# The negated row maxima of the attention scores: turned in a tile of their own and added to the turned q by VectorE, in place of turning q a second time

**Profiler page.** One profiled execution on the slowest core, in us unless ns is written; L12 is line 12 of the kernel. 1 busy time (PEld: TensorE's weight loads), 2 busy tenths in 40 slices (PEclk: granted clock), 3 DMA queues, 4 the chain that ended last, 5 costly groups with the idle time before them and its releaser, 6 DMA issues.

```text
span 805.7 us, 12547 instructions
## 1 busy us (share of the span) xinstructions
PE 584.3 (73%) x4390; PEld 458.3 (57%) x4391; DVE 342.9 (43%) x882; ACT 212.7 (26%) x364; POOL 176.0 (22%) x175
## 2 busy tenths in 40 slices
PE   1588688679997650699999960079999752999940
PEld 1267678546775540478777840047776641787730
DVE  2545566535764440134333323346665351332311
ACT  2001111104553400234444410024443200444400
POOL 2032343300111068000000018612231043000034
PEclk9988887859998555599999985569999655999985
DMA  9999111061000012011111102297000001111113
GB/s 222 243 287 230 43 43 43 0 201 36 2 2 2 1 36 52 23 37 38 35 34 39 34 26 51 65 216 227 2 2 2 1 21 36 34 38 35 34 29 78
DMA packets 50405, 51.97 MB, mean 64 GB/s; under 512 B 11987, under 2 KB 42952, under 8 KB 50368
## 3 DMA queue, kind: packets, MB, share of 16 engines
q1 hardware_dynamic: 40386, 40.73, 19.6%
q0 software_dynamic: 8448, 5.59, 3.1%
q10 hardware_dynamic: 1536, 5.16, 2.2%
HBM read 39.24 MB, written 12.09 MB: 64 GB/s over the span
## 4 chain that ended last, share of the span: by engine, by line
PE 65%; POOL 12%; DMA 8%; DVE 7%; issue 6%; ACT 1%; SPq 1%; POOLq 0%; DVEq 0%; ACTq 0%
PE pm L1099 28%; PE psq L1099 24%; PE pm L1102 7%; PE psq L1102 5%; POOL xs L624 5%; POOL w L631 5%; DMA tokbias<-in_tok_bias 3%; DMA w<-in_x 2%; DMA xs<-xall,slot 1%; DMA w<-ys,slot 1%; POOL small L571 1%; SPq L382 1%; DMA xb<-xs 0%; POOL scratch L602 0%; DMA ys<-scratch 0%
## 5 line engine op out<-in xcount | busy, mean ns | idle before, releaser
L1099 PE MATMUL psq<-w,xbT 97*128 (+1 forms) x344 | 124.6, 506 | 1.7 <-DVE xbT L995 0.9
L631 POOL DMA_INDIRECT w<-ys,slot x33 | 45.7, 1385 | 271.4 <-DMA ys<-scratch 262.0
L532 ACT ACTIVATE e_store<-psq 128x384 f32<-128x384 f32 x86 | 42.1, 490 | 221.3 <-PE psq L1099 221.3
L1099 PE MATMUL pm<-w,scratch 128*128 x516 | 91.2, 327 | 2.3 <-DVE scratch L1000 2.3
L1099 PEld LDWEIGHTS psq<-w,xbT 97*128 97x128 f32 (+1 forms) x344 | 64.7, 198 | 39.8 <-issue 7.3
L1099 PEld LDWEIGHTS pm<-w,scratch 128*128 128x128 f32 x516 | 83.0, 190 | 3.3 <-issue 2.7
L1102 PE MATMUL pm<-ident,xn 111*96 111x111 f32 (+1 forms) x66 | 15.0, 319 | 68.6 <-DVE xn L799 50.9
L1099 PE MATMUL pm<-qkv,xnT 96*111 96x384 f32 (+3 forms) x176 | 56.6, 451 | 1.9 <-ACT xnT L457 1.8
L624 POOL DMA_INDIRECT xs<-xall,slot x33 | 44.8, 1359 | 54.8 <-DVE slot L946 45.3
L532 ACT ACT_TABLE_LOAD x43 | 55.2, 1283 | 0.8
L995 DVE TENSOR_SCALAR xbT<-pm,gain,shift 96x128 f32<-96x128 f32 x52 | 18.9, 402 | 80.0 <-PE pm L1102 80.0
(11 more groups left out here) (169 smaller groups left out, 977.0 us busy)
## 6 DMA issues: line engine op xcount, KB each, us to landing
w<-in_w SPq DMA_DIRECT2D x4, 2304.0 KB
w<-in_w SPq DMA_DIRECT2D x12, 768.0 KB
w<-in_x ACTq DMA_DIRECT2D x12, 420.0 KB, 5.0
xb<-xs SPq DMA_DIRECT2D x43, 96.0 KB, 1.9
ys<-scratch SPq DMA_DIRECT2D x43, 96.0 KB, 1.6
w<-in_wsh SPq DMA_DIRECT2D x5, 720.0 KB
xs<-xb SPq DMA_DIRECT2D x1, 2496.0 KB, 10.3
xs<-xb SPq DMA_DIRECT2D x1, 1632.0 KB, 15.1
```

The lines of the kernel that those rows point to most:

```text
L532: nc.scalar.activation(hb[:, half * HALF:(half + 1) * HALF], ps[0][:, half, 0:HALF], ACT.Gelu).then_inc(m["gelu_done"], 1)
L631: nc.gpsimd.indirect_dma_start(out=back[0:rows(t), j, t, :], out_offset=None, in_=ys[l], in_offset=at).then_inc(back_in[t], 16)
L1099: return nc.tensor.matmul(dst, lhsT, rhs, start=first, stop=last, skip_group_check=True)
```

**Starting point.**

- median of 3 runs: 810.54 us (805.73 to 812.54)
- profiled execution, its own time: 807.55 us
- its span: 805.7 us
- TensorE (PE) matmul, busy: 584.3 us, 73%
- TensorE weight load (PEld), busy: 458.3 us, 57%
- VectorE (DVE), busy: 342.9 us, 43%
- ScalarE (ACT), busy: 212.7 us, 26%
- GpSimd (POOL), busy: 176.0 us, 22%
- granted TensorE clock, mean: 0.823

**Task.**

```python
# tokens of 32 images: 36 patches and one class token each, width 192
h = tokenise(x)
h = h + decay_attention(layernorm(h))
# layer 0: 12 heads of 16, no mask but within an image; then 8 experts, top 2
# layer 1: the same with rotary q and k, a causal mask and a sink logit; 8 experts, top 1
q, k, v = split(norm(h) @ W_qkv + b)
att = softmax(q @ k.T * 16 ** -0.5)          # per image and head
y = (att @ v) @ W_proj + b_proj
h = h + y
h = h + experts(layernorm(h))
```

**Modification.**

`peaks`, a tile of 128 columns per row, takes the 12 negated maxima of a row: head 4c + r has its own at column HD + c of the r-th 32. One turn of it gives a 128-row block that holds every head's maximum, in a row of its own for each c. VectorE adds this block to each of the three pieces of the turned q. The constants of k hold a 1 in row HD + c for the heads of piece c alone, and the image rows and the sink row move down by two. The clearing of the spare column of `qkpad` falls away, and GpSimd clears the two `peaks` tiles once.

```diff
--- before.py
+++ after.py
@@ -35,7 +35,7 @@
 HP = 32
 HC = H * HP // 128
 QUADS = 128 // HP
-SINK_ROW = HD + 4
+SINK_ROW = HD + 6
 K1 = R + 1
 EXPERTS, FF = 8, 768
 FB = FF // 128
@@ -209,6 +209,7 @@
         rot2 = [x.take([R, 2 * H, HD]) for x in rooms1]
 
 
+        peaks = slots("peaks", [R, QUADS, HP])
         qkpad = slots("qkpad", [RP, 2, H, HP])
         vone = slots("vone", [K1, H, HP])
         kT = slots("kT", [128, HC, K1])
@@ -239,7 +240,7 @@
         A = sems("centred weighted squared tok_var tok_root stats_done var_ready root_done tok_turned tok_evac_act tok_evac_dve tok_mm h0_done normed turned kept_stats kept_var rooted "
                  "xnT_done qkv_mm qkv_done score_mm score_done out_mm h1_done", "_a")
         L = sems("kept_stats kept_var rooted normed turned xnT_done qk_mm v_mm qk_added swapped qk_done v_done k_turned q_turned "
-                 "kT_done qT_done score_mm max_done q2_turned q2T_done scoreT_mm exp_done pv_mm oTs_done back_turned o_done "
+                 "kT_done qT_done score_mm max_done peaks_turned q2T_done scoreT_mm exp_done pv_mm oTs_done back_turned o_done "
                  "o_turned oT_done proj_mm y_done normed2 turned2 xnT2_done logit_mm h_added", "_l")
         M = [sems("logit_done gates_shifted gates_exp gates_done gatesT_mm gatesT_done bias_mm bias_added keep_done slots_mm "
                   "experts_found slots_done scattered x_turned xbT_done up_mm gelu_done h_turned hbT_done down_mm "
@@ -343,7 +344,7 @@
         def has(t):
             return 0 <= t < TILES
 
-        PADS = 6
+        PADS = 8
         ROOT_CREDIT = 2
         Y_CREDIT = 1
         first_loads = [(count[:], a["c_count"].partition_broadcast(RP)), (ident[:], a["c_ident"]),
@@ -495,10 +496,6 @@
                         n, k, p = rows(after), after + l * TILES, after % 2
                         act.wait_ge(L["k_turned"], k + 1)
                         copy(kT[p][:, :, 0:n], by_chunk(qk_bank, n)).then_inc(L["kT_done"], 1)
-                    if has(i):
-                        n, k, p = rows(i), i + l * TILES, i % 2
-                        act.wait_ge(L["q2_turned"], k + 1)
-                        copy(qT[p][:, :, 0:n], by_chunk(turn_bank, n)).then_inc(L["q2T_done"], 1)
                     if has(behind):
                         n, k, p = rows(behind), behind + l * TILES, behind % 2
                         act.wait_ge(L["o_turned"], k + 1)
@@ -558,6 +555,8 @@
 
             nc.gpsimd.memset(logits[:], 0.0).then_inc(pads_set, 1)
             nc.gpsimd.memset(means[:], 0.0).then_inc(pads_set, 1)
+            for p in range(2):
+                nc.gpsimd.memset(peaks[p][:], 0.0).then_inc(pads_set, 1)
             nc.gpsimd.memset(minushalf[:], -0.5).then_inc(pool_step, 1)
             nc.gpsimd.memset(xb[:], 0.0).then_inc(zero_set, 1)
             nc.gpsimd.memset(ones[:], 1.0).then_inc(pads_set, 1)
@@ -774,8 +773,8 @@
                     if has(i):
                         n, k, p = rows(i), i + l * TILES, i % 2
                         dve.wait_ge(L["score_mm"], k + 1)
-                        V.tensor_reduce(qkpad[p][0:n, 0, :, HD].rearrange("p (c r) -> p r c", c=HC),
-                                        all_scores(n, n + l), AX.X, ALU.max, negate=True).then_inc(L["max_done"], 1)
+                        V.tensor_reduce(peaks[p][0:n, :, HD:HD + HC], all_scores(n, n + l), AX.X, ALU.max,
+                                        negate=True).then_inc(L["max_done"], 1)
                     if has(after):
                         n, k, p = rows(after), after + l * TILES, after % 2
                         dve.wait_ge(L["q_turned"], k + 1)
@@ -783,6 +782,11 @@
                             sink_key(p, TAIL)
                             st.after(st.n)
                         V.tensor_copy(qT[p][:, :, 0:n], by_chunk(qv_bank, n)).then_inc(L["qT_done"], 1)
+                    if has(i):
+                        n, k, p = rows(i), i + l * TILES, i % 2
+                        dve.wait_ge(L["peaks_turned"], k + 1)
+                        V.tensor_tensor(qT[p][:, :, 0:n], qT[p][:, :, 0:n], turn_bank[:, 0:n].unsqueeze(
+                            1).to_broadcast((128, HC, n)), ALU.add).then_inc(L["q2T_done"], 1)
                     if has(behind):
                         n, k, p = rows(behind), behind + l * TILES, behind % 2
                         dve.wait_ge(L["back_turned"], k + 1)
@@ -807,7 +811,6 @@
                         acc = qk_bank[0:n, 0:2 * D].rearrange("p (h d) -> p h d", d=HD)
                         bias = w["bqkv"][0:n, 0:2 * D].rearrange("p (h d) -> p h d", d=HD)
                         dst = qkpad[p][0:n, :, :, 0:HD].rearrange("p a h d -> p (a h) d") if l == 0 else qk[p][0:n]
-                        V.memset(qkpad[p][0:n, 0, :, HD], 0.0)
                         V.tensor_tensor(dst, acc, bias, ALU.add).then_inc(L["qk_done" if l == 0 else "qk_added"], 1)
                         if l == 1:
                             dve.wait_ge(L["qk_added"], ahead + 1)
@@ -1212,7 +1215,8 @@
                         pe.wait_ge(L["max_done"], k + 1)
                         if has(ahead):
                             pe.wait_ge(L["xnT_done"], k + 3)
-                        turn_heads(turn_bank, p, n, 0).then_inc(L["q2_turned"], 1)
+                        turn(turn_bank[:, 0:n], peaks[p][0:n].rearrange("p r d -> p (r d)"), n
+                             ).then_inc(L["peaks_turned"], 1)
                     if has(ahead):
                         n, k, p = rows(ahead), ahead + l * TILES, ahead % 2
                         pe.wait_ge(L["xnT_done"], k + 1)
@@ -1389,10 +1393,11 @@
     causal[1] = causal[0].T
     causal[2, :R, :R] = i[:, None] < i[None, :]
     pads = np.zeros((R, 2, H, HP), np.float32)
-    pads[:, 1, :, HD] = 1
+    for k in range(HC):
+        pads[:, 1, QUADS * k:QUADS * (k + 1), HD + k] = 1
     for k in range(3):
-        pads[:, 0, :, HD + 1 + k] = (image == k)[:, None]
-        pads[:, 1, :, HD + 1 + k] = np.where(image == k, 0, -1e30)[:, None]
+        pads[:, 0, :, HD + HC + k] = (image == k)[:, None]
+        pads[:, 1, :, HD + HC + k] = np.where(image == k, 0, -1e30)[:, None]
     pads[:, 0, :, SINK_ROW] = 1
     vone = np.zeros((K1, H, HP), np.float32)
     vone[:, :, HD] = 1
@@ -1466,7 +1471,8 @@
         return np.ascontiguousarray(v.reshape(2, KD, -1).swapaxes(0, 1))
 
     sinks = np.zeros((QUADS, HP, HC), np.float32)
-    sinks[:, HD] = HD ** -0.5
+    for k in range(HC):
+        sinks[:, HD + k, k] = HD ** -0.5
     sinks[:, SINK_ROW] = f["L1_attn_sinks"].reshape(HC, QUADS).T
     a = {
         "x": np.ascontiguousarray(tokens), "cls_tok": f["cls_tok"].reshape(1, D),
```

**Outcome.** About level: a run takes 0.47% more time than it did.

The changed kernel took 814.43 us (median of 22 runs, 807.25 to 823.15) against 810.39 us before (22 runs, 805.73 to 814.32). The ratio is 1.0047, 95% interval 1.0025 to 1.0069: slower by about 0.5%, where 808.5 us in a range of 802.5 to 814 had been forecast. The profiled execution took 818.14 us, above its own median, so its span of 816.3 us holds some of the spread from run to run as well.

What follows compares the result with a forecast made beforehand. TensorE's queue was taken to bound both layers' attention: 4.3 us saved over 22 tiles, mostly lost to waiting for o, about 0.1 us a tile or 2 us kept, giving 808.5 us, range 802.5 to 814.

Steps and rivals of the forecast that it cites:

- one sum for all 22 tiles: Attention of both layers: about 0.1 us kept a tile, about 2 us in all over the 22 tiles.
- The strongest way to slower: VectorE's addition starts late and takes longer; o comes 0.3 us later, 22 waits cost 6.6 us, giving 817 us.
- the 2 us that had been forecast for all: Whole kernel, both layers' attention: net gain of about 2 us, from an estimated 0.1 us kept a tile.
- the saving on TensorE: TensorE's queue in attention: one turn of q stays of three, 0.19 us a tile falls away, 4.3 us over 22 tiles.
- what is kept of it in the steady state: Attention tiles: most of the 0.19 us saving becomes a wait for o; about 0.1 us kept a tile.
- a wait for o, partly made good: o ends at about 234.6 us, TensorE could take it at 234.3; qk product no longer running into that turn gives some back.
- The rival that fell: Experiments' Theory B, not in the prediction: two turns fewer leave TensorE less work, so its clock comes later, goes earlier; no chance given.

**Why the prediction was wrong.**

**Main cause.** VectorE's addition stands ahead of the product that makes o, the attention output that TensorE turns (transposes) next. In the last two tiles of each layer, the drain, TensorE has nothing else to do, so it waits 1.2 to 1.3 us for o where it had waited 0.7 to 0.8 us, and then its clock can be taken from full to half (2.4 to 1.2 GHz) earlier: in layer 0 of the profiled execution 3.3 us after the start of the tenth tile's maxima in place of 11.7 us. The rest of that drain then ran at 1.2 GHz; it took 36.0 us for 30.3. With eight turns for nothing put into these waits, o no earlier and all else as changed, the kernel took 0.9978 of the time before (interval 0.9954 to 1.0001), where the change took 1.0047 (1.0025 to 1.0069). With the addition moved behind o in these two tiles alone it took 0.9978 as well (0.9950 to 1.0005). So the clock is most of what the waits cost; their length alone is little: o is 0.3 to 0.4 us late in four tiles, which I estimate at 1.5 us in all, and the filled kernel has that lateness too.

The early fall does not follow every such wait. In the profiled executions of the four kernels with a bare wait of 1.3 us it came in four of eight drains. Whether the same eight turns would speed up the kernel before as well was not run; its waits of 0.7 to 0.8 us were not followed by an early fall, and its drains (30.3 and 30.6 us) were as short as the filled ones (30.3 and 30.7).

The Trainium skill, "TensorE: Matmul & The Clock Gate", section "A second HAM failure mode: psum-queue depth-cycling", tells of a kernel whose TensorE idled only briefly between groups of matmuls and yet went back and forth between its two clock levels. That is another kernel, in which such idles were frequent, but the trace here agrees that short idles can cost clock: the granted clock goes from 1.00 to 0.50 right behind a wait of 1.3 us, in four of eight drains, and not there when the wait is filled.

**The step that failed: one sum for all 22 tiles.** The prediction took TensorE to be the limit throughout, with gaps of about 0.2 us at most, and multiplied the saving of a tile in the steady state, where another tile's work fills every wait, by 22. In the drain that does not hold, and the trace of the kernel before already shows it: TensorE waits 0.81 and 0.67 us for o there. VectorE's chain is the path, the addition stands on it, and there the clock answered. The strongest way to slower that the prediction named, 817 us, was a late o in every tile, 0.3 us in each of 22; in the steady state that did not happen, so its nearness to the measured 814.4 us is chance. With the drain mended by the other order, or filled, the ratio of 0.9978 would be a gain of 1.8 us (0.0022 of 810 us), close to the 2 us that had been forecast for all; but both intervals reach 1, so that this gain is one is not shown.

**A step left out: the clock.** The forecast priced every microsecond at the clock of the rows it read. TensorE has fewer matmuls after the change and was busy 593.4 us for 584.3.

**Near: the saving on TensorE.** The prediction counted 0.19 us a tile for two turns of q fewer. Between two kernels in which TensorE does not wait for o in the steady state, the one before and the one with the addition behind o, the period, the time from one tile to the next, fell by 0.14 us (7.08 to 6.94): the turns take 0.19 us less of the queue, and the qk product behind them, 1.49 us in place of 1.46, gives a little back.

**Near in amount, wrong in reason: what is kept of it in the steady state.** The prediction let most of the saving go into a wait for o, partly made good, and kept 0.1 us a tile. The period fell by 0.14 to 0.15 us, from 7.08 to 6.93 and from 8.34 to 8.19 us. A wait for o of 0.42 us did appear, but it cost nothing, since the qk product's matmuls still ran: without it, with the addition behind o in all tiles, the period was 6.94 us too.

**The rival that fell.** That TensorE's missing work by itself makes the kernel slower does not hold. With the maxima turned three times, thus TensorE's work as before but o late, the ratio was 1.0042 (1.0007 to 1.0077); with the work missing in all tiles but the addition behind o in the drain, it was 0.9978. What the missing turns add to the bare waits, 0.16 us of the growth of 0.50 us in the first, was not tried by itself.

**Open.** With the addition behind o in all tiles the mean clock was 0.812 over its runs, against 0.818 before, and the ratio 0.9984; so fewer turns may cost some clock elsewhere. In the profiled executions of the change and of four of the six other kernels that were run the first two tiles of layer 0 ran at half clock (steps of 7.7 to 9.4 us in place of about 7), in the others not, or for part of the first step only; the two kernels that have the copy of q and no addition are not among those five. As far as one execution each can tell, it does not go with the loss: two of the four are the two at 0.9978, and the kernel with the addition behind o in all tiles but the drain has none of it and took 1.0029 (0.9998 to 1.0059). What sets it was not tried.

**What to carry to other kernels.**

A software pipeline has tiles at its end where the work that hid a chain of waits is missing; price a change there by the waits of those tiles, and not by the steady period times their number. An operation added to an engine that is idle half of the time still lengthens whatever comes behind it in that engine's program order: put it behind the result that another engine waits for. Where TensorE starts to wait in a stretch of little work, look at the granted clock behind the wait before adding up the wait itself.

**What the runs showed of the hardware.**

Waits of 1.30 to 1.34 us, with matmuls before and after, were followed within 1 us by the fall of TensorE's granted clock from 1.00 to 0.50 in four of eight drains, one execution of each kernel; with waits of 0.72 to 0.89 us in the same place the level held for at least 8.5 us from the start of the drain in six of six. Eight turns whose result nobody reads, 0.81 us of weight loads in the first wait of layer 1, held the full level until 14.9 and 17.9 us into the drain, and made the whole kernel faster than the change without them (0.9978 for 1.0047 of the time before).
